# Two orders in the first attention layer: when later weight quarters are fetched, and where the second norm stands in the output projection

## The chip, the cores and the metric

The kernel runs on the eight cores of one Trainium2 chip. Every core runs the same program on one of eight sequences; no core talks to another. The metric is the device time of the slowest core in microseconds, the median of several runs. The profile is of one execution, on its slowest core (core 7).

## The reference, cut to what matters

Two transformer layers, each x = x + attention(layernorm(x)) and then x = x + ffn(layernorm(x)). The change touches the first layer's attention alone, a causal attention whose score of a query and a key is a second-order Taylor polynomial of exp(q.k/4) and not a softmax:

```python
x = x + _L0_attn_ref(_layernorm(x), Wq, Wk, Wv, Wo)   # 16 heads, q and k of 16 features, v of 64
A = jnp.tril(einsum(taylor_exp(q), taylor_exp(k)))    # 1 + s + s*s/2 for every query and key
y = (A @ v) / A.sum(-1)
out = y.transpose(0, 2, 1, 3).reshape(b, l, 1024) @ Wo
x = x + _L0_ffn_ref(_layernorm(x), ...)               # its layernorm is the second norm below
```

A core holds one sequence: 2048 tokens of 1024 features, 16 tiles of 128 tokens.

## The kernel before, in words

Four stages follow each other: `emit_l0attn`, `emit_l0ffn`, `emit_l1attn`, `emit_l1ffn`. Each has a block in which the five engines run their own instruction lists and meet through semaphores; x stays in SBUF (`xs`) for the whole kernel. The change is in `emit_l0attn` and in the list that orders it, `a0_order`.

**The start.** SP issues the four loads of x (L281, four tiles each) and behind them the 0.5 KB vector `qb` (L284). POOL issues the first quarter of the projection weights (L252), writes constants, signals them (`cst`, L270) and then issues the other three weight quarters (L272). Behind these, POOL waits until the projections are done (L273), and then loads `wo` (L274) and the first weights of the FFN (L276). The quarters are stored as f32 and become bf16 on the way. VectorE takes the statistics of the first four tiles, ScalarE normalises them, TensorE transposes them (L81), ScalarE evicts the transposes (L87).

**The list.** `a0_order` writes one list that TensorE, ScalarE and VectorE all walk through, each doing its own part of an item:

- P: one of 17 pieces of a quarter's projections (q and k at L318, v at L325), which VectorE evicts (L465, L470). L465 adds `qb` to q and k, so its first run waits for that load. After a group of four tiles VectorE prepares the next group's norm (L443).
- S: scores of one unit (two heads, 512 queries, 128 keys; L340), squared by ScalarE (L415); on the diagonal VectorE applies the triangular mask (L483).
- V: values and denominators (L357, L361). S of the next pair of units stands ahead of V of this one.
- E: the end of a column of 512 queries: ScalarE takes the reciprocal of the denominators (L422, L424), VectorE writes the result `yT` (L489).
- W: half an output projection of a tile (eight matmuls, L383), added to x by VectorE (L495).
- N: statistics of the tile's second norm on VectorE (L57, L59) and its reciprocal root on ScalarE (L64, L67).
- Y: VectorE normalises the tile into `lsn`, which has two buffers (L74).
- Q: TensorE transposes the tile (L81), ScalarE evicts it to `lnT`, the FFN's input (L87).

P, W and Q share two PSUM banks in turn; an item waits until the item two places before it in this turn has been evicted (`bank_free`). Four columns of queries are worked through for each of eight pairs of heads. In the last pair, tiles become ready for the output projection four at a time, at the end of each column, and `finish` puts one tile behind each following pair of units; the last four tiles come together at the end. A tile's entry is W, W, N of that tile and then Y, Q of the tile before.

Of the kernel before, what the change touches and what calls it, by code (L numbers as in the profile page):

```python
# [15 lines left out]
NT = 16  # L16
# [130 lines left out]
def a0_order():  # L147

    units, batches = [], []
    for p in range(8):
        for c in range(4):
            js = list(range(4 * c + 4))
            for b in range(0, len(js), 2):
                batches.append((p, c, [len(units) + x for x in range(2)], b + 2 == len(js)))
                units += [(p, c, js[b]), (p, c, js[b + 1])]
    out = [("P", 0, i) for i in range(A0_PIECES)]  # L160
    out += [("S", u) for u in batches[0][2]]
    done = {g: A0_PIECES if g == 0 else 0 for g in range(5)}
    ready = []

    def finish(ti):
        out.extend([("W", ti, 0), ("W", ti, 1), ("N", ti)])
        if ti >= 1:
            out.extend([("Y", ti - 1), ("Q", ti - 1)])
    for k, (p, c, us, last) in enumerate(batches):
        if k + 1 < len(batches):  # L170
            out += [("S", u) for u in batches[k + 1][2]]
        out += [("V", u) for u in us]
        g = p // 2
        if last:
            out.append(("E", 4 * p + c))
        if g < 3:
            due = ((k % 40 + 1) * A0_PIECES + 39) // 40
            while done[g + 1] < due:
                out.append(("P", g + 1, done[g + 1]))
                done[g + 1] += 1  # L180
        if p == 7:
            if last:
                ready += range(4 * c, 4 * c + 4)
            if ready and k + 1 < len(batches):
                finish(ready.pop(0))
    for ti in ready:
        finish(ti)
    return units, out + [("Y", NT - 1), ("Q", NT - 1)]


def emit_l0attn(nc, p, xs, ident, x_in, w0_d, wo_d, qb_d, w_d, acc, lnT_next, wgu, wgu_d, w_gu):
    units, order = a0_order()
    users = [it for it in order if it[0] in "PWQ"]
    bank = {it: n for n, it in enumerate(users)}
    turn = {it: sum(x[0] == it[0] for x in users[:n]) for n, it in enumerate(users)}
    diag = {u: n for n, u in enumerate(u for u, (_, c, j) in enumerate(units) if j >= 4 * c)}

    with contextlib.ExitStack() as es:
# [6 lines left out]
        def sem(name):  # L205
            return es.enter_context(nc.semaphore(p + name))
# [28 lines left out]
        l_x = [sem(f"x{g}") for g in range(4)]  # L235
# [13 lines left out]
        with nc.Block() as blk:  # L249
            @blk.gpsimd  # L250
            def _(g):
                g.dma_start(w0[:, 0, :, :], w0_d[0, :, :, :]).then_inc(wq[0], 16)  # L252
                g.memset(eps[:, :], 2e-12)
                g.memset(N1.rstd[:, NT:NT + 1], LN_EPS)
                g.memset(N2.rstd[:, NT:NT + 1], LN_EPS)
                g.memset(ident[:, :], 1.0)
                g.memset(ones[:, :], 1.0)
                g.memset(c128[:, :], 128.0)
                g.memset(ew[:, :], 0.0)
                g.memset(triu[:, :], 1.0)  # L260
                g.memset(step[:, :], 1.0)
                g.drain()
                g.memset(ew[:, 15:16], 1.0)
                g.affine_select(ident[:, :], ident[:, :], [[1, 128]], ALU.is_equal, 0.0,
                                channel_multiplier=-1)
                g.affine_select(triu[:, :], triu[:, :], [[1, 128]], ALU.is_ge, 0.0,
                                channel_multiplier=-1)
                g.affine_select(step[:, :], step[:, :], [[1, NT]], ALU.is_ge, 0.0,
                                base=-1, channel_multiplier=-1)
                g.drain().then_inc(cst, 1)  # L270
                for q in range(1, 4):
                    g.dma_start(w0[:, q, :, :], w0_d[q, :, :, :]).then_inc(wq[q], 16)  # L272
                g.wait_ge(s_pj, A0_PIECES * 4)  # L273
                g.dma_start(wo[:, :, :], wo_d).then_inc(s_wo, 16)  # L274
                for c in range(3):
                    g.dma_start(wgu[:, c, :, :, :], wgu_d[c, :, :, :, :]).then_inc(w_gu[c], 16)  # L276
# [16 lines left out]
            def _(t):  # L293
                t.wait_ge(cst, 1)
                for it in order:
                    if it[0] == "P":
                        _, g, i = it
                        n = bank[it]
                        if g == 0 and i == 0:
# [64 lines left out]
                    elif it[0] == "E":  # L364
                        pr, c = it[1] // 4, it[1] % 4
                        later = step[:, 4 * c:4 * c + 4].unsqueeze(2).broadcast_to([16, 4, 128])
                        for h in range(2):
                            vc = 64 * (2 * (pr % 2) + h)
                            t.matmul(yy[64 * h:64 * (h + 1), :], vs[:, pr // 2 % 2, vc:vc + 64],
                                     later, start=False, stop=True)  # L370
                        for h in range(2):
                            mm = t.matmul(dn[64 * h:64 * (h + 1), :], c128[:, :],
                                          later, start=False, stop=True)
                        mm.then_inc(s_ch, 1)
                    elif it[0] == "W":
                        _, ti, n2 = it
                        n = bank[it]
                        if ti == 0 and n2 == 0:
                            t.wait_ge(s_wo, 16)
                        bank_free(t, n)  # L380
                        t.wait_ge(s_y, 29 + ti // 4)
                        for j in range(ND):
                            mm = t.matmul(pj[:, n % 2, :], yT[:, j, 128 * ti:128 * (ti + 1)],  # L383
                                          wo[:, j, 512 * n2:512 * (n2 + 1)],
                                          start=(j == 0), stop=(j == ND - 1))
                        mm.then_inc(s_wp, 1)
                    elif it[0] == "Q":
                        n = bank[it]
                        bank_free(t, n)
                        norm_pe_transpose(t, N2, lsn, ident, as_tiles(pj[:, n % 2, :]), it[1])  # L390
# [1111 lines left out]
```

## Time and profile before

| | |
|---|---|
| median of 3 runs | 2496.49 us (2494.23 to 2497.75) |
| the profiled execution | 2493.66 us |
| its span, core 7 | 2492.1 us |
| spans of the eight cores | 2476.6 to 2492.1 us |
| mean granted TensorE clock, core 7 | 0.880 |
| TensorE busy | 2018.5 us (81%) |
| VectorE, ScalarE, GpSimd busy | 1164.5, 1087.2, 28.7 us |
| the output projection of this stage | 580 to 771 us of the span |

The profile names engines PE (TensorE), PEld (its weight loads), DVE (VectorE), ACT (ScalarE), POOL (GpSimd) and SP. Times are counted from the first instruction of the core. A line of code is written L383; a helper's line covers all its uses, so the tile names tell them apart (`a0pj` is the PSUM pair of the projections, `a0lsn` the normalised tile). A group's busy time counts overlapping matmuls once, while a matmul's own duration runs from its start to its modelled end. A granted clock of 1.00 is 2.4 GHz, 0.50 is 1.2 GHz.

### The profile page before, as it was taken

What the parts mean: (1) busy time and instruction counts of PE and PEld (TensorE: products, weight loads), DVE (VectorE), ACT (ScalarE), POOL (GpSimd) and SP (SyncE); (2) the same over time, 40 slices, a digit from 0 to 9 for tenths busy, and PEclk for the clock granted to TensorE, in tenths of its full rate; (3) what the DMA queues carried; (4) which work ended last, traced back from release to release, by engine and by line L of the source; (5) the groups of instructions that cost most, each with busy time, mean ns of one, the idle gap of its engine ahead of it and who ended that gap; (6) DMA issues with size and microseconds to landing.
All of it is one profiled execution on the core that took longest, in us unless ns stands there. A gap on an engine that the chain in (4) does not pass through costs nothing. (4 is left out here: it accounts for less than half of the span.)

```text
span 2492.1 us, 34819 instructions; the slowest of 8 cores (2476.6 to 2492.1 us)
## 1 busy us (share of the span) xinstructions
PE 2018.5 (81%) x12314; PEld 933.5 (37%) x12314; DVE 1164.5 (47%) x2056; ACT 1087.2 (44%) x1961; POOL 28.7 (1%) x72
## 2 busy tenths in 40 slices
PE   2688787887668999599984788877789289997999
PEld 1433333322223444244432344443444144434444
DVE  2322444523333552152224566666565758885442
ACT  1456555564331110011001377777663667884331
POOL 0000000000000000000000000000000000000000
PEclk8699988877788999799996888988889589998999
DMA  8000333330005771472001100000010122223222
GB/s 202 1 1 8 133 131 128 143 60 1 0 1 128 228 218 52 77 207 47 1 9 26 26 10 10 10 10 10 2 35 1 69 102 77 73 72 135 102 102 85
DMA packets 60071, 170.09 MB, mean 68 GB/s; under 512 B 3840, under 2 KB 36608, under 8 KB 48896
## 3 DMA queue, kind: packets, MB, share of 16 engines
q1 hardware_dynamic: 53536, 134.31, 15.7%
q0 software_dynamic: 6368, 33.56, 8.1%
q8 instruction: 105, 1.72, 0.3%
q14 instruction: 62, 0.51, 0.1%
HBM read 167.85 MB, written 33.55 MB: 81 GB/s over the span
## 5 line engine op out<-in xcount | busy, mean ns | idle before, releaser
L626 PE MATMUL f0R<-lnT,wgu 128*128 128x512 bf16 x1536 | 335.6, 382 | 27.5 <-DMA wgu<-f0wgu_d 27.5
L415 ACT ACTIVATE a0bq<-a0S 128x1024 bf16<-128x1024 f32 (+1 forms) x320 | 266.4, 895 | 186.3 <-PE a0S L340 186.0
L626 PEld LDWEIGHTS f0R<-lnT,wgu 128*128 128x128 bf16 x1536 | 151.2, 99 | 211.6 <-issue 33.0
L1274 PE MATMUL g1hp<-g1q1T,g1t 128*128 128x512 bf16 x1024 | 225.6, 381 | 6.0 <-DVE g1a L1394 4.5
L1298 PE MATMUL g1hp<-g1t,g1q1T 128*128 128x512 fp8e4 x1024 | 222.9, 381 | 1.8 <-ACT g1q1T L1349 1.8
L657 ACT ACTIVATE f0si<-f0R 128x1024 bf16<-128x1024 f32 x48 | 49.1, 1023 | 387.2 <-PE f0R L626 387.1
L357 PE MATMUL a0y<-a0bq,a0vv 128*64 128x512 bf16 (+3 forms) x640 | 134.0, 414 | 50.9 <-ACT a0bq L415 20.3
L1064 ACT ACTIVATE a1pt<-a1T 128x768 bf16<-128x768 bf16 (+2 forms) x152 | 118.3, 785 | 116.5 <-PE a1T L944 106.6
L676 DVE TENSOR_TENSOR f0hT<-f0si,f0R 128x1024 bf16<-128x1024 bf16 x48 | 58.6, 1222 | 225.7 <-PE f0R L626 225.7
L880 PE MATMUL a1pj<-a1lnT,a1wqk 128*128 128x512 bf16 x512 | 152.8, 455 | 5.8 <-ACT a1lnT L140 5.8
L1274 PEld LDWEIGHTS g1hp<-g1q1T,g1t 128*128 128x128 fp8e4 x1024 | 98.6, 98 | 132.8 <-issue 20.1
L1298 PEld LDWEIGHTS g1hp<-g1t,g1q1T 128*128 128x128 bf16 x1024 | 100.6, 98 | 123.8 <-issue 4.2
L340 PE MATMUL a0S<-a0qT,a0kT 32*128 32x512 bf16 (+3 forms) x640 | 110.4, 390 | 32.6 <-ACT a0bq L415 28.0
L361 PE MATMUL a0d<-a0bq,a0ones 128*64 128x512 bf16 (+3 forms) x640 | 129.8, 405 | 0.0
L1349 ACT ACTIVATE g1q1T<-g1a 128x1024 bf16<-128x1024 int32 x64 | 67.7, 1057 | 121.5 <-DVE g1a L1417 119.1
L642 PE MATMUL f0R<-f0wdA,f0hT 128*128 128x512 bf16 x512 | 115.7, 379 | 0.0
L944 PE MATMUL a1T<-ident,a1pp 128*128 128x128 bf16 x744 | 69.4, 234 | 54.2 <-DVE a1yT L1141 48.2
L1041 ACT ACTIVATE a1pp<-a1S,a1nm 128x192 bf16<-128x192 f32 x248 | 104.6, 422 | 13.5 <-DVE a1nm L1107 11.9
L1391 DVE SCALAR_TENSOR_TENSOR g1a<-g1hp,g1cs,g1a 128x2047 f32<-128x2047 f32 x32 | 75.2, 2350 | 57.4 <-ACT g1a L1329 57.4
L1417 DVE TENSOR_TENSOR g1a<-g1q1T,g1a 128x1024 int32<-128x1024 bf16 x64 | 75.6, 1222 | 51.6 <-DMA g1q1T<-hs_scr 48.4
L693 DVE SCALAR_TENSOR_TENSOR xs<-f0R,xs 128x1024 f32<-128x1024 f32 x32 | 39.2, 1225 | 123.9 <-PE f0R L642 123.9
L1044 ACT ACTIVATE a1pp<-a1S,a1nm 128x128 bf16<-128x128 f32 x248 | 92.2, 372 | 0.0
(189 smaller groups left out, 2988.5 us busy)
## 6 DMA issues: line engine op xcount, KB each, us to landing
a0wst<-g1w_d SPq DMA_DIRECT2D x32, 1024.0 KB, 5.3
f0wst<-g1w_d SPq DMA_DIRECT2D x32, 1024.0 KB, 6.2
hs_scr<-g1hsp SPq DMA_DIRECT2D x32, 512.0 KB, 3.2
g1q1T<-hs_scr SPq DMA_DIRECT2D x8, 2048.0 KB, 9.2
wgu<-f0wgu_d POOLq DMA_DIRECT2D x24, 512.0 KB, 6.5
xs<-x SPq DMA_DIRECT2D x4, 2048.0 KB, 37.7
t_scr<-f0wt SPq DMA_DIRECT2D x32, 256.0 KB, 2.7
g1t<-t_scr SPq DMA_DIRECT2D x2, 4096.0 KB, 12.8
```

The lines of the kernel that those rows point to most:

```text
L340: mm = t.matmul(sS[:, u % 2, h, n0:512], kT[a:a + 32, pr // 2 % 2, 128 * j:128 * (j + 1)], qT[a:a + 32, pr // 2 % 2, 512 * c + n0:512 * (c ...
L357: t.matmul(yy[64 * h:64 * (h + 1), n0:512], vv[:, pr // 2 % 2, j, vc:vc + 64], bq[:, u % 4, h, n0:512], start=(j == 0), stop=False)
L361: mm = t.matmul(dn[64 * h:64 * (h + 1), n0:512], ones[:, :], bq[:, u % 4, h, n0:512], start=(j == 0), stop=False)
L415: s.activation(bq[:, u % 4, :, n0:512], sS[:, u % 2, :, n0:512], AF.Square).then_inc(s_sq, 1)
L626: mm = t.matmul(R[:, k % 4, 512 * n2:512 * (n2 + 1)], wgu[:, cc % 3, x, j, :], lnT[:, j, t0 + 512 * n2:t0 + 512 * (n2 + 1)], start=(j == 0 ...
L642: mm = t.matmul(R[:, k % 4, 512 * n2:512 * (n2 + 1)], hT[:, c, 128 * ti:128 * (ti + 1)], wd[:, 512 * n2:512 * (n2 + 1)], start=(c == 0), s ...
L880: mm = t.matmul(pj[:, n % 2, :], wqk[:, a % 2, int(kind == "k"), j, :], lnT[:, j, 512 * c:512 * (c + 1)], start=(j == 0), stop=(j == ND - 1))
L1041: s.activation(pp[:, m % 2, u, lo:lo + 192], sS[:, m % 2, u, 0:192], AF.Exp, bias=nm[:, m % 2, 0, u:u + 1], accum_out=den[:, m % 2, 0, u:u ...
L1044: act = s.activation(pp[:, m % 2, u, 256:384], sS[:, m % 2, u, 192:320], AF.Exp, bias=nm[:, m % 2, 1, u:u + 1], accum_out=den[:, m % 2, 1, ...
L1064: s.activation(pt[:, b % 2, lo:hi], tq[:, b % 2, lo:hi], AF.Copy).then_inc(s_ev, 1)
L1274: mm = t.matmul(hc[:, c % 2, 512 * n4:512 * (n4 + 1)], t1[:, j, 128 * c:128 * (c + 1)], q1T[:, j, 512 * n4:512 * (n4 + 1)], start=(j == 0) ...
L1298: mm = t.matmul(hp[:, dslot[ti % 4], 512 * n2:512 * (n2 + 1)], hsq[:, e % 2, c, 128 * tc:128 * (tc + 1)], t2[:, c, 512 * n2:512 * (n2 + 1) ...
```

## The change

In `a0_order`, an entry of `finish` for tile i becomes Y of tile i-1, both W of tile i, Q of tile i-2, N of tile i; the list's end gets the transposes that are left. In POOL's list, a wait for the last of the four loads of x stands ahead of the three later weight quarters. No instruction of the computing engines and no transfer is added or taken away.

```diff
--- before.py
+++ after.py
@@ -163,9 +163,12 @@
     ready = []
 
     def finish(ti):
-        out.extend([("W", ti, 0), ("W", ti, 1), ("N", ti)])
         if ti >= 1:
-            out.extend([("Y", ti - 1), ("Q", ti - 1)])
+            out.append(("Y", ti - 1))
+        out.extend([("W", ti, 0), ("W", ti, 1)])
+        if ti >= 2:
+            out.append(("Q", ti - 2))
+        out.append(("N", ti))
     for k, (p, c, us, last) in enumerate(batches):
         if k + 1 < len(batches):
             out += [("S", u) for u in batches[k + 1][2]]
@@ -185,7 +188,7 @@
                 finish(ready.pop(0))
     for ti in ready:
         finish(ti)
-    return units, out + [("Y", NT - 1), ("Q", NT - 1)]
+    return units, out + [("Q", NT - 2), ("Y", NT - 1), ("Q", NT - 1)]
 
 
 def emit_l0attn(nc, p, xs, ident, x_in, w0_d, wo_d, qb_d, w_d, acc, lnT_next, wgu, wgu_d, w_gu):
@@ -268,6 +271,7 @@
                 g.affine_select(step[:, :], step[:, :], [[1, NT]], ALU.is_ge, 0.0,
                                 base=-1, channel_multiplier=-1)
                 g.drain().then_inc(cst, 1)
+                g.wait_ge(l_x[3], 16)
                 for q in range(1, 4):
                     g.dma_start(w0[:, q, :, :], w0_d[q, :, :, :]).then_inc(wq[q], 16)
                 g.wait_ge(s_pj, A0_PIECES * 4)
```

## Rows read from the trace of the kernel before

**Rows 1.** Timeline, 0 to 100 us: start, duration, engine, instruction [idle before <-releaser].
```profile
35.66 5.56 PE L318 MATMUL a0pj<-a0lnT,a0w 128*128 128x512 bf16 x16 [1.26 <-ACT a0lnT L87]
...
56.38 0.75 DVE L465 TENSOR_SCALAR a0qT<-a0pj,a0qb 128x512 bf16<-128x512 f32 x1 [21.66 <-DMA a0qb<-a0qb_d]
...
57.28 5.02 PE L325 MATMUL a0pj<-a0w,a0lnT 128*128 128x256 bf16 x32 [16.06 <-DVE a0qT L465]
...
63.01 0.15 DVE L443 SCALAR_TENSOR_TENSOR a0nb<-a0n1mv,a0n1rstd 128x4 f32<-128x4 f32 x1
...
72.46 5.93 PE L318 MATMUL a0pj<-a0lnT,a0w 128*128 128x512 bf16 x16 [1.54 <-ACT a0lnT L87]
...
78.23 3.66 PE L325 MATMUL a0pj<-a0w,a0lnT 128*128 128x256 bf16 x32
...
82.60 0.15 DVE L443 SCALAR_TENSOR_TENSOR a0nb<-a0n1mv,a0n1rstd 128x4 f32<-128x4 f32 x1
```

**Rows 2.** Lines 281 and 272: issues (first to last), time to landing.
```profile
L281 SPq DMA_DIRECT2D xs<-x x4: 435/493/12137, 1.1 to 2.6; - x4
...
DMA to landing us min/median/max: 17.2/37.7/53.4
...
L272 POOL DMA_DIRECT2D a0w<-a0w_d x3: 535/548/574, 18.7 to 19.8; - x3
...
DMA to landing us min/median/max: 13.4/20.9/28.9
```

**Rows 3.** Busy time by stretches: engines, granted clock, DMA share, GB/s.
```profile
18.00:24.00 6.00, 0.00 (x0) 0.00 (x0) 5.36 (x11) 0.00 (x0) 1.79 (x5) 1.00 1.00 322
24.00:48.00 24.00, 9.60 (x48) 5.04 (x48) 5.95 (x14) 10.67 (x13) 0.00 (x0) 0.97 1.00 202
```

**Rows 4.** The waits, 580 to 771 us: total, times, longest.
```profile
PE a0pj L81 <- DVE a0lsn L74: 50.6, 15, 3.4
```

**Rows 5.** The timeline of the output projection's last tiles, from 757 us.
```profile
757.54 1.01 PE L81 MATMUL a0pj<-ident,a0lsn 128*128 128x128 bf16 x8 [3.38 <-DVE a0lsn L74]
...
758.34 6.05 PE L383 MATMUL a0pj<-a0wo,a0yT 128*128 128x512 bf16 x16
...
764.50 0.69 DVE L495 TENSOR_TENSOR xs<-a0pj,xs 128x512 f32<-128x512 f32 x1 [1.74 <-PE a0pj L383]
...
766.82 1.68 DVE L74 TENSOR_SCALAR a0lsn<-xs,a0n2mv,a0n2rstd 128x1024 bf16<-128x1024 f32 x2
...
767.31 0.20 ACT L67 ACTIVATE a0n2rstd<-a0n2rstd 128x1 f32<-128x1 f32 x1
```

**Rows 6.** The timeline of its first tiles, 588 to 609 us.
```profile
588.24 3.63 PE L383 MATMUL a0pj<-a0wo,a0yT 128*128 128x512 bf16 x16
...
595.18 0.61 PE L81 MATMUL a0pj<-ident,a0lsn 128*128 128x128 bf16 x8 [3.31 <-DVE a0lsn L74]
...
596.80 1.72 ACT L415 ACTIVATE a0bq<-a0S 128x1024 bf16<-128x1024 f32 x2
...
597.93 0.43 DVE L483 SCALAR_TENSOR_TENSOR a0bq<-a0bq,a0triu 128x256 bf16<-128x256 bf16 x1 [2.89 <-ACT a0bq L415]
...
598.19 4.22 PE L383 MATMUL a0pj<-a0wo,a0yT 128*128 128x512 bf16 x16
...
608.33 4.27 PE L383 MATMUL a0pj<-a0wo,a0yT 128*128 128x512 bf16 x16
```

**Rows 7.** Stretches around the output projection, columns as in rows 3.
```profile
580.00:771.00 191.00, 129.36 (x608) 50.59 (x608) 65.83 (x112) 55.78 (x88) 0.00 (x0) 0.77 0.00 1
781.00:830.00 49.00, 49.00 (x229) 22.21 (x227) 20.69 (x18) 7.16 (x7) 1.59 (x3) 1.00 0.93 219
```

**Rows 8.** The timeline, 125 to 131 us: the second quarter's first projection.
```profile
129.93 1.46 PE L318 MATMUL a0pj<-a0lnT,a0w 128*128 128x512 bf16 x3
```

**Rows 9.** Groups by line, 580 to 771 us: busy, mean, idle before.
```profile
L383 PE MATMUL a0pj<-a0wo,a0yT 128*128 128x512 bf16 x256 | 78.0, 473 | 10.6 <-DVE a0yT L489 10.6
...
L81 PE MATMUL a0pj<-ident,a0lsn 128*128 128x128 bf16 x128 | 13.4, 270 | 50.6 <-DVE a0lsn L74 50.6
```

## The prediction

> **What bounds the kernel now.** The change lies in the first of four stages, so I read that stage and not the shares of the whole. I began with the timeline of its start [rows 1], since the added wait stands there. TensorE has computed its first projection from 35.66 us on; VectorE could evict it, but sits idle 21.66 us until 56.38 for the 0.5 KB vector qb, and TensorE's next piece (L325) follows at 57.28. Later groups of four tiles have no such hole: there L325 starts 5.77 us after L318 (72.46 to 78.23), here 21.62.
>
> Then I asked what qb waits for. It is issued on SP's queue behind the four loads of x (512 tokens of 1024 f32, 2.10 MB each). The first of these lands at 1.1 + 17.2 = 18.3 us, the last at 2.6 + 53.4 = 56.0, just ahead of qb; the three later weight quarters, issued from 18.7 us on, land 13.4 to 28.9 us after their issue [rows 2]. The table by stretches shows the price of sharing: 322 GB/s while x moves nearly alone (18 to 24 us), 202 GB/s while the weights move too (24 to 48 us) [rows 3]. So the weights, which nobody needs yet, hold back x and with it qb.
>
> For the second edit I read the chain of waits of the output projection, 580 to 771 us: 15 times TensorE waits for the normalised tile, 50.6 us in all and at most 3.4 [rows 4]. The timeline shows why. After a tile's last matmul VectorE adds the residual, takes statistics and only then normalises the tile before it (L74), for which TensorE's transposes (L81) stand waiting 3.38 us [rows 5]. Between tiles the attention of the last heads runs, with the same stop [rows 6]. TensorE is busy 129.36 of 191 us there at a mean granted clock of 0.77 [rows 7].
>
> **The change part by part.**
> *Weights after x.* The wait goes in POOL's queue behind the constants' signal, so nobody's start moves. Behind it stand the three issues themselves, then the wait for the projections and with it the loads of wo and the first FFN weights, which that later wait holds anyway. The three quarters' issue moves from 18.7 us to where x has landed. From 18.3 us, 6.29 MB of x are left; at 322 GB/s that is 19.5 us, so x lands at 37.8, and qb (now within 0.4 us of it) at about 38.2. VectorE must have evicted the first projection (about 0.75 us) before TensorE can go on at 35.66 + 5.77 = 41.43, so qb may land until 40.6: it is in time, the wait goes whole, and TensorE's own piece is late next. The norm of the next group (L443) came 4.37 us after L325 in the second group (78.23 to 82.60), so it starts at 45.80 and not at 63.01: 17.2 us. Nothing better is in reach, as TensorE's start at 35.66 hangs on x's first load, which lands before the moved issues. The other end: if x runs at 202 GB/s all the same, it needs 31.1 us, lands at 49.4, and the gain is 56.38 less about 49.8, 6.6 us. I take 17.2, as the 322 is this transfer's own row. Everything behind hangs on this chain, and I let it shift whole.
> The quarters themselves cost nothing: the cover is the projections of the first quarter. The second is wanted at 129.93 us [rows 8], 112.7 after the shift; issued at 37.8 and landing 28.9 us later at worst, it is there at 67. If that cover were gone, each microsecond of lateness would be one of TensorE's.
>
> *Order of the output projection.* On TensorE the transposes move from tile i-1 to tile i-2, on ScalarE so does their eviction, now ahead of the rsqrt of tile i; on VectorE the normalisation moves ahead of tile i's adds. No instruction and no transfer is added or removed; the PSUM banks alternate as before. The 15 waits go, as the normalisation stands one tile's matmuls earlier: -50.6 us.
> What is late next. First, VectorE normalises tile i right after its statistics, and now waits for ScalarE's rsqrt. From the last add's end (764.50 + 0.69 = 765.19) to the end of the second normalisation (766.82 + 1.68 = 768.50) are 3.31 us [rows 5], and two adds of 0.69 with their gaps (1.5) close the ring: 4.8 us a tile, under TensorE's 6.05 + 1.01 at 1.2 GHz and just over its 3.63 + 0.61 at 2.4 GHz [rows 5, 6]. Where the next scores need the triangular mask, ScalarE's squares (1.7) and a mask (0.43, with its wait some 0.7) enter: 7.2 us, against some 5.8 that TensorE needs at 2.4 GHz for its 4.24 and about 1.5 of scores and values (the last 38 us of the term below, over 18 rounds, at its ratio). Both only cut what the clock may give: 3 tiles by 0.6 and 2 by 1.4, 5 us. Second, where a column of attention ends and the next projection waits for it (three times inside this stretch), ScalarE's squares now stand behind the rsqrt of a tile just projected; I put 1.5 us on each, an estimate from the 2.3 us between last add and rsqrt's end [rows 5] less TensorE's transposes and scores in that time: +4.5 us.
> *Clock.* The projections take 78.0 us for 256 matmuls, 4.88 a tile; a tile takes 3.63 us at 2.4 GHz and 6.05 at 1.2 [rows 5, 6, 9]. The low stretches follow TensorE's stops, and the stops go. Upper end: high everywhere but behind the four waits for attention, 12 x 3.63 + 4 x 6.05 = 67.8, 10 us less; transposes 16 x 0.61 against 13.4, 4 less; the remaining 38 us of scores and values by the same ratio of 3.63 to 4.88, 10 less; together -24, of which the ring takes 5: -19. Lower end, 1.2 GHz throughout: 16 x 6.05 is 19 more, the transposes 3, the rest 9: +31. The nearest row is the stretch after 781 us, where TensorE never stops and the clock reads 1.00 [rows 7]; but the waits for attention stay. I take half of the upper end, -9.
> Sum of the second edit: -50.6 + 4.5 - 9 = -55.
>
> The granted clock of 0.77 here, against 1.00 where TensorE runs through [rows 7], is what the clock term rests on. The Trainium skill (TensorE: Matmul & The Clock Gate, section HAM oscillation) says that matmul bursts broken by idle gaps start each at half clock; by that the whole -19 would come, the trace agrees as far as those two rows go, and it is the second case below. The same page (section Seeing it yourself) speaks against it: a limiter takes a die to 13/16 once three of its cores run dense matmuls; by that the clock would give next to nothing here (3.63 x 16/13 = 4.47 a tile), and the sum would be -63 and not -72. The rows do not show it: 229 matmuls in 49 us with eight cores at work are 214 ns each [rows 7].
>
> **Sum.** -17.2 - 55 = -72.2 us. The profiled execution took 2493.7 us, 2.8 under the median of 2496.5, so 2421.5 there and 2424.3 beside the median.
>
> **The rivals.**
> *The clock comes back whole* (second edit -50.6 + 4.5 - 19 = -65): 2414. For it, 1.00 behind 781 us; against it, the four waits that stay.
> *The clock stays at 1.2 GHz* (-50.6 + 4.5 + 31 = -15): 2464. For it, the last four tiles, all at 6.05 [rows 5]; against it, 3.63 right after an unbroken stretch [rows 6].
> *x is no faster alone* (first edit -6.6): 2435.
> *The order does not do what it says:* TensorE waits as long as now for something else, say the add that frees the transposes' bank and now stands behind the normalisation. Then only -17.2 is left: 2479. Against it, the ring of 4.8 to 7.2 us.
> *Slower: the ring becomes the bound.* VectorE's normalisation now stands before the adds, which release TensorE's banks, and behind ScalarE's rsqrt. Should the ring take in another round of squares on each side of the rsqrt (two of 1.7) and the transposes' eviction (1.0), it would be 11.6, and with 0.7 for a second mask 12.3 against today's 10.14 a tile [rows 6]: 15 x 2.2 = 33, less 17.2, is 2512. It decides from 11.3 us a tile on. Against it, ScalarE's busy time is 55.78 of 191 us [rows 7], so its queue is rarely backed up.
>
> **How the numbers follow.** Forecast 0.58, clock whole 0.15, clock low 0.10, x no faster 0.10, order without effect 0.04, slower 0.03. The forecast with a clock term from 0 to -19 spans 2414 to 2433. Leaving out 0.17 (clock low, no effect, slower), the range reaches from just under the second case, 2411, to x no faster together with an unchanged clock, 2444. About 0.2% (5 us) is what a measurement of this kernel can tell from no change; every case but the last is faster by more, so faster 0.95, same 0.02, slower 0.03.
>
> **What would show it.** Right: L465's first start near 39 us with no wait for qb's transfer; L325 near 41.4 and L443 near 45.8; some 320 GB/s until x has landed, weights behind it; no stop of L81 for L74 in the middle of the output projection; 191 us from the first output matmul to the stage's end shrunk to about 136, with a granted clock above 0.77. Wrong: VectorE still waiting for qb behind 41 us; L383 or L81 waiting for the adds as long as it now waits for L74; a stage clock under 0.7; or a later stage that grows by what the first one gave.

## The result and the profile after

The changed kernel takes 2411.58 us (median of four runs) beside 2495.36 of the kernel before: a ratio of 0.966, 95% interval 0.9641 to 0.9679, or 80 to 90 us faster. The forecast was 2424.3 with a range from 2411 to 2444: the direction was right, and the size was not. One of the four runs was disturbed on one die; the three others have a median of 2410.4, just below the range. In the profiled executions 2493.66 us became 2412.75, 80.9 less, and about the same stands at the later marks: the first FFN matmuls start at 690.2 and not 771.5 (81.3), the last stage's first statistics at 1859.7 and not 1940.6 (80.9). All of the gain is made in the first stage and none of it is given back.

The start, in the timeline of the changed kernel (its slowest core, core 6, where no other is named; start, duration, engine, line, instruction, idle before and releaser). Four lines were added above, so L318 is L322 now, L325 is L329, L443 is L447, L465 is L469 and L383 is L387:

```profile
35.86 5.97 PE L322 MATMUL a0pj<-a0lnT,a0w 128*128 128x512 bf16 x16 [1.26 <-ACT a0lnT L87]
...
36.66 1.64 POOL L276 DMA_DIRECT2D a0w<-a0w_d  x3 [18.61 <-DMA xs<-x]
...
39.55 0.75 DVE L469 TENSOR_SCALAR a0qT<-a0pj,a0qb 128x512 bf16<-128x512 f32 x1 [7.08 <-PE a0pj L322]
...
41.67 3.66 PE L329 MATMUL a0pj<-a0w,a0lnT 128*128 128x256 bf16 x32
...
46.04 0.15 DVE L447 SCALAR_TENSOR_TENSOR a0nb<-a0n1mv,a0n1rstd 128x4 f32<-128x4 f32 x1
```

These answer to [rows 1]: VectorE evicts the first projection at 39.55 us and waits for TensorE alone, L329 follows at 41.67 (57.28 before), L447 at 46.04 (63.01). POOL stands 18.61 us for x and issues the weights at 36.66. The four loads of x and the three weight quarters, issue to landing, beside [rows 2]:

```profile
L285 SPq DMA_DIRECT2D xs<-x x4: 418/498/11617, 1.1 to 2.6; - x4
...
DMA to landing us min/median/max: 17.4/26.2/33.5
...
L276 POOL DMA_DIRECT2D a0w<-a0w_d x3: 535/547/574, 36.7 to 37.7; - x3
...
DMA to landing us min/median/max: 10.7/17.4/22.4
```

The last of x lands at 2.6 + 33.5 = 36.1 us (56.0 before), the last quarter at 37.7 + 22.4 = 60.1, long before TensorE's second quarter (129.93 in the kernel before). Busy time by stretches (PE, PEld, DVE, ACT, POOL, granted clock, DMA share, GB/s), beside [rows 3, 7]:

```profile
18.00:24.00 6.00, 0.00 (x0) 0.00 (x0) 5.19 (x11) 0.00 (x0) 0.05 (x1) 1.00 1.06 342
24.00:36.00 12.00, 4.18 (x33) 3.22 (x34) 6.05 (x15) 10.50 (x13) 0.00 (x0) 1.00 0.95 330
...
561.60:690.20 128.60, 102.80 (x599) 43.93 (x607) 64.67 (x112) 56.40 (x88) 0.21 (x2) 0.87 0.00 1
...
561.10:690.10 129.00, 104.49 (x609) 44.05 (x609) 64.67 (x112) 56.41 (x88) 0.22 (x2) 0.87 0.00 1
```

x now moves at 342 and 330 GB/s up to its end, where x and the weights together had 202. The third line is the output projection, first output matmul to first FFN matmul, on core 6, whose trace lacks ten matmul records; the fourth is the same on core 7 of this execution, where none is missing, and what follows is read there. The stage takes 129.0 us for 191, TensorE is busy 104.49 us for 129.36, and the clock is 0.87 for 0.77. So TensorE stands still 24.5 us instead of 61.6 (37 less), and does the same work in 25 us less. The waits in the stage on core 7 (total, times, longest), beside [rows 4]:

```profile
PE a0pj L387 <- DVE a0yT L493: 12.8, 4, 5.2
...
DVE a0lsn L74 <- ACT a0n2rstd L67: 9.1, 11, 0.8
...
PE a0S L344 <- ACT a0bq L419: 5.5, 4, 2.3
...
PE a0pj L81 <- DVE xs L499: 2.7, 4, 1.9
PE a0pj L81 <- DVE a0lsn L74: 2.6, 1, 2.6
```

and the groups by line (busy us, mean ns, idle before), beside [rows 9]:

```profile
L387 PE MATMUL a0pj<-a0wo,a0yT 128*128 128x512 bf16 x256 | 66.7, 420 | 13.7 <-DVE a0yT L493 12.8 <-DVE xs L499 0.8 <-issue 0.2
...
L81 PE MATMUL a0pj<-ident,a0lsn 128*128 128x128 bf16 x128 | 9.7, 219 | 5.5 <-DVE xs L499 2.7 <-DVE a0lsn L74 2.6
```

The 50.6 us for L74 are down to one wait of 2.6, at the very end. New stops stand in their place: scores that wait 5.5 us for ScalarE's squares, transposes that wait 2.7 us for an add, and 12.8 us in place of 10.6 at the four waits for attention. The projections take 66.7 us for 78.0. The last tiles, on core 6, beside [rows 5]:

```profile
674.42 0.61 PE L81 MATMUL a0pj<-ident,a0lsn 128*128 128x128 bf16 x8 [0.29 <-DVE xs L499]
...
675.21 3.61 PE L387 MATMUL a0pj<-a0wo,a0yT 128*128 128x512 bf16 x15 [0.19 <-issue]
...
677.41 0.81 DVE L74 TENSOR_SCALAR a0lsn<-xs,a0n2mv,a0n2rstd 128x1024 bf16<-128x1024 f32 x1 [0.83 <-ACT a0n2rstd L67]
678.14 1.48 DVE L499 TENSOR_TENSOR xs<-a0pj,xs 128x512 f32<-128x512 f32 x2
```

The last three projections run at 2.4 GHz (3.61 us each at a granted clock of 1.00, 6.05 before), the next one starts right behind the transposes, and VectorE normalises 0.8 us after its own statistics, as foreseen.

### The profile page after: what moved, and what is told of

The parts are those of the page before. It is cut to its first block and busy times, and to the rows that moved or that the text cites. A ratio compares the mean times of both kernels' runs of the same rounds, so it can differ in the third digit from the quotient of the medians.

```text
span 2411.2 us, 34668 instructions; the slowest of 8 cores (2396.4 to 2411.2 us)
## 1 busy us (share of the span) xinstructions
PE 1968.7 (82%) x12162; PEld 926.4 (38%) x12314; DVE 1163.3 (48%) x2056; ACT 1088.2 (45%) x1961; POOL 28.7 (1%) x72
## 3 DMA queue, kind: packets, MB, share of 16 engines
q1 hardware_dynamic: 53536, 134.31, 17.2%
## 5 line engine op out<-in xcount | busy, mean ns | idle before, releaser
L680 DVE TENSOR_TENSOR f0hT<-f0si,f0R 128x1024 bf16<-128x1024 bf16 x48 | 58.6, 1221 | 225.7 <-PE f0R L630 225.7
L884 PE MATMUL a1pj<-a1lnT,a1wqk 128*128 128x512 bf16 x474 | 138.2, 445 | 15.2 <-issue 8.4
## 6 DMA issues: line engine op xcount, KB each, us to landing
g1t<-t_scr SPq DMA_DIRECT2D x2, 4096.0 KB, 12.8
```

Source lines behind the costliest of these rows:

```text
L884: mm = t.matmul(pj[:, n % 2, :], wqk[:, a % 2, int(kind == "k"), j, :], lnT[:, j, 512 * c:512 * (c + 1)], start=(j == 0), stop=(j == ND - 1))
```

## The experiments

All ratios are against the kernel before on the same chip, with the 95% interval in brackets. "Stage" is from the first output matmul to the first FFN matmul.

**One edit at a time.** First the wait alone, in the kernel before:

```diff
                 g.drain().then_inc(cst, 1)
+                g.wait_ge(l_x[3], 16)
                 for q in range(1, 4):
```

> Only the wait ahead of the later weight quarters, in the kernel before; the output projection in its old order. If the two edits add up and the first is worth what its own chain shows (L443 17.0 us earlier, first scores 18.0 us earlier), this runs 17 to 19 us under the kernel before, at about 2477 us, with the output projection still 190 us long. Rival: the shift of the start brought the change of clock in the output projection; then the projection's stage is shorter here too and the gain is well over 20 us.

Measured: 0.9933 (0.9919 to 0.9946), 17 us. Its stage, by stretches:

```profile
563.80:754.70 190.90, 129.36 (x608) 50.56 (x609) 65.49 (x112) 55.77 (x88) 0.20 (x1) 0.77 0.00 1
```

190.9 us and a clock of 0.77, as before: the earlier start does nothing for the output projection. The rival falls.

Then the order alone, the changed kernel without that wait:

```diff
-                g.wait_ge(l_x[3], 16)
```

> Only the new order of the output projection, in the kernel before; the weights issued as before, so VectorE waits for qb until 56 us. If the edits add up, the stage from the first output matmul to the first FFN matmul shrinks from 191 us to about 129, and the time is 62 to 66 us under the kernel before, at about 2431 us. Rival: the order's gain leans on the earlier start; then it is under 55 us.

Measured: 0.9765 (0.9751 to 0.9779), 58.6 us. That is less than the 62 to 66 expected; the rival (under 55) lies just outside the interval, which reaches from 55 to 62. What settles it is the stage, as long and as fast as in the changed kernel though the start is the old one (core 6):

```profile
578.20:707.20 129.00, 104.50 (x609) 44.15 (x609) 64.67 (x112) 56.40 (x88) 0.25 (x2) 0.87 0.00 1
```

The two apart make 75 us; the changed kernel, run once more beside other runs:

> The changed kernel itself, beside the next three on one chip. 80 to 85 us under the kernel before on this chip; the sum of the two single edits measured apart was 75 (16.7 and 58.6), within their intervals, so no more than 5 us should be left for the two together.

gave 0.9678 (0.9664 to 0.9693), 80 us. The edits add up to within what these intervals leave.

**Is it the weights, or only qb?** The kernel before with qb's load ahead of x's, the weights as they were:

```diff
             def _(sp):
+                sp.dma_start(qb[:, :], qb_d).then_inc(cstd, 16)
                 for g in range(4):
...
-                sp.dma_start(qb[:, :], qb_d).then_inc(cstd, 16)
```

> The kernel before with the 0.5 KB load of qb moved ahead of the four loads of x on SP's queue; the weight quarters are issued as before and share with x. If the weights cost time only through qb, VectorE evicts the first projection at 39 us, L325 starts near 41.4, and the gain is that of the wait alone, 15 to 18 us (the last quarter of x, landing at 56, is wanted only in the fourth group). Rival: x itself, landing at the shared rate, stops VectorE's statistics in the third or fourth group; then L325 still starts near 41 but the gain by the first scores is 8 us or less.

Measured: 0.9931 (0.9914 to 0.9947), the gain of the other edit. The timeline of its start, and the landing of x:

```profile
38.67 0.75 DVE L465 TENSOR_SCALAR a0qT<-a0pj,a0qb 128x512 bf16<-128x512 f32 x1 [4.30 <-PE a0pj L318]
...
40.12 3.66 PE L325 MATMUL a0pj<-a0w,a0lnT 128*128 128x256 bf16 x32
...
44.49 0.15 DVE L443 SCALAR_TENSOR_TENSOR a0nb<-a0n1mv,a0n1rstd 128x4 f32<-128x4 f32 x1
...
49.18 1.29 DVE L57 BATCH_NORM_STATS2 a0n1st<-xs 128x6 f32<-128x512 f32 x2 [4.54 <-DMA xs<-x]
...
L282 SPq DMA_DIRECT2D xs<-x x4: 421/500/10987, 1.5 to 3.0; - x4
...
DMA to landing us min/median/max: 16.4/36.5/51.9
```

L325 starts at 40.12 though the last of x lands only at 3.0 + 51.9 = 54.9 us. VectorE does wait 4.54 us for x ahead of the third group's statistics, but these are done at 55.5, while TensorE is still at the second group's projections (53.77 to 59.75). So the slower x held nobody up that mattered; the price of the shared transfers was paid through qb alone.

**Is it the stop, or the clock behind it?** The kernel before, with matmuls that nobody reads in TensorE's stop:

```diff
+FILL = 14
...
                         bank_free(t, n)
+                        for _ in range(FILL):
+                            t.matmul(pj[:, n % 2, :], yT[:, 0, 0:128], wo[:, 0, 0:512],
+                                     start=True, stop=True)
                         norm_pe_transpose(t, N2, lsn, ident, as_tiles(pj[:, n % 2, :]), it[1])
```

> The kernel before with 14 extra matmuls of 512 columns ahead of every transposition of the second norm, into the PSUM bank that the transposes then overwrite; nobody reads their results. They run while TensorE would stand still for the normalised tile (3.4 us; 14 matmuls are 3.0 us at 2.4 GHz and 6.0 at 1.2). The waits for the normalisation stay in the order, only TensorE no longer stops. If its stops are what lowers the clock, the stage's granted clock rises from 0.77 to 0.9 or more, an output projection of a tile takes about 3.6 us and not 4.9, and although nothing else is gained the kernel gets 10 to 24 us faster (about 2478 us). Rival: the clock in this stage is set by something else, such as the chip's load; then the projections stay at 4.9 us a tile and the time is that of the kernel before or more.

Measured: 0.9926 (0.9901 to 0.9951), 18 us faster although TensorE does more. The stage by stretches, four steps of one tile, and the groups by line (rows of core 6):

```profile
578.60:747.10 168.50, 149.27 (x833) 64.33 (x833) 65.64 (x112) 55.89 (x88) 0.24 (x2) 0.94 0.00 1
```

```profile
589.60 3.19 PE L392 MATMUL a0pj<-a0wo,a0yT 128*128 128x512 bf16 x14
...
592.14 0.79 DVE L74 TENSOR_SCALAR a0lsn<-xs,a0n2mv,a0n2rstd 128x1024 bf16<-128x1024 f32 x1
...
593.08 0.61 PE L81 MATMUL a0pj<-ident,a0lsn 128*128 128x128 bf16 x8 [0.29 <-DVE a0lsn L74]
...
595.08 3.63 PE L384 MATMUL a0pj<-a0wo,a0yT 128*128 128x512 bf16 x16
```

```profile
L384 PE MATMUL a0pj<-a0wo,a0yT 128*128 128x512 bf16 x256 | 65.9, 416 | 11.8 <-DVE a0yT L493 11.8
L392 PE MATMUL a0pj<-a0wo,a0yT 128*128 128x512 bf16 x224 | 51.0, 379 | 0.0
...
L81 PE MATMUL a0pj<-ident,a0lsn 128*128 128x128 bf16 x128 | 9.7, 218 | 5.3 <-DVE a0lsn L74 5.3
```

The old dependency is all there: L392 fills the time until L74 has run. But the next projection takes 3.63 us, the clock reads 0.94, and the stage is 168.5 us, 22 under that of the kernel before. Less the 51.0 us of filler, TensorE's own work takes 98.3 us in place of 129.4. These 31 us are the clock's part by itself; the stage gains 22 of them, since the filler is some 9 us longer than the stops that it fills (TensorE stands 19.2 us for 61.5).

The opposite, the changed kernel with a stop put back:

```diff
                         bank_free(t, n)
+                        t.wait_ge(N2.st, min(it[1] + 3, NT))
                         norm_pe_transpose(t, N2, lsn, ident, as_tiles(pj[:, n % 2, :]), it[1])
```

> The changed kernel, in which TensorE also waits for the statistics of tile i before it transposes tile i-2: a stop of about 2.4 us a tile comes back without the old dependency. If a stop costs itself and the clock behind it, 15 stops give about 36 us and some 15 to 24 us of slower matmuls: 2460 to 2470 us, a stage clock near 0.78. Rival: a stop costs only itself; then the projections stay at 3.6 us a tile, the clock near 0.87 and the time under 2450 us.

Measured: 0.9869 (0.9853 to 0.9885), 48 us above the changed kernel by the difference to its repeat. The stage by stretches, the wait that was put in, and one tile:

```profile
563.40:736.40 173.00, 117.70 (x599) 46.99 (x607) 65.29 (x112) 54.92 (x88) 0.22 (x2) 0.81 0.00 1
```

```profile
PE a0pj L81 <- DVE a0n2mv L59: 39.4, 14, 4.1
```

```profile
612.96 3.40 PE L387 MATMUL a0pj<-a0wo,a0yT 128*128 128x512 bf16 x15 [0.16 <-issue]
619.07 0.81 PE L81 MATMUL a0pj<-ident,a0lsn 128*128 128x128 bf16 x8 [2.71 <-DVE a0n2mv L59]
619.81 1.03 PE L344 MATMUL a0S<-a0qT,a0kT 32*128 32x512 bf16 x4
```

The stage is 44.4 us longer than the changed kernel's (core 4, with ten matmul records missing, beside core 6, where as many are missing): TensorE stands 55.3 us for 25.8 (29.5 more), and its work takes 117.7 us for 102.8 (14.9 more). Behind a stop of 2.71 us the scores take 1.03 us (1.2 GHz) and not 0.60. A third of what these stops cost is clock. The time, 2457.4 us, came out just under the 2460 to 2470 expected, and above the rival's 2450; the split of the stage, not the total, decides for the first theory.

**Which of the two moves does it?** The transposes a tile later, the normalisation back behind the statistics:

```diff
-        if ti >= 1:
-            out.append(("Y", ti - 1))
         out.extend([("W", ti, 0), ("W", ti, 1)])
         if ti >= 2:
             out.append(("Q", ti - 2))
         out.append(("N", ti))
+        if ti >= 1:
+            out.append(("Y", ti - 1))
```

> The changed kernel with the normalisation of tile i-1 back behind the statistics of tile i; only the transposes stay a tile later. If the lag of the transposes alone takes the stop away, TensorE finds the normalised tile ready as before, VectorE no longer waits for ScalarE's rsqrt (9.1 us of such waits in the changed kernel), and the time is 0 to 4 us under the changed kernel. Rival: the early normalisation is what took the stop away; then TensorE waits some 3 us a tile for L74 again and the time is 30 us or more above the changed kernel.

and the normalisation earlier, the transposes of tile i-1 as they were:

```diff
-        if ti >= 2:
-            out.append(("Q", ti - 2))
+        if ti >= 1:
+            out.append(("Q", ti - 1))
...
-    return units, out + [("Q", NT - 2), ("Y", NT - 1), ("Q", NT - 1)]
+    return units, out + [("Y", NT - 1), ("Q", NT - 1)]
```

> The changed kernel with the transposes of tile i-1 behind the projection of tile i, as before the change; only the normalisation stands earlier. It ends about 3.3 us after the last add of tile i-1, while the projection of tile i still runs for 3.6 us, so one of the two moves should be enough: within 4 us of the changed kernel, with small waits of L81 for L74 where masks or squares lie in between. Rival: both moves are needed; then TensorE waits 1 to 2 us a tile for L74, the clock sinks again, and the time is 20 to 40 us above the changed kernel.

Measured: 0.9672 (0.9652 to 0.9692) and 0.9706 (0.9677 to 0.9735), beside 0.9678 of the changed kernel; stages of 127.1 and 129.4 us beside 129.0. The waits of the first:

```profile
PE a0pj L81 <- DVE a0lsn L74: 3.2, 2, 2.9
...
PE a0pj L81 <- DVE xs L499: 1.1, 1, 1.1
```

and of the second:

```profile
DVE a0lsn L74 <- ACT a0n2rstd L67: 9.1, 11, 0.8
...
PE a0pj L81 <- DVE a0lsn L74: 3.4, 1, 3.4
...
PE a0pj L81 <- DVE xs L499: 2.7, 5, 1.4
```

Either move takes the stop away alone, and both rivals fall; the changed kernel does it twice. The second is 7 us slower by its ratio, more than the 4 expected, though the intervals meet. Only the second pays for it with VectorE's waits for the rsqrt, as the changed kernel does.

**The stops that came instead.** The rsqrt of tile i behind the squares of the next scores, at the head of the next tile's entry ("R" is what ScalarE did at "N"; the list's end gets its last one):

```diff
         if ti >= 1:
-            out.append(("Y", ti - 1))
+            out.extend([("R", ti - 1), ("Y", ti - 1)])
...
```

> The changed kernel with ScalarE's rsqrt of tile i moved to the next tile's entry, behind the squares of the next scores; VectorE's statistics stay. In the changed kernel the squares stand behind the rsqrt, TensorE's scores wait 5.5 us for them and the four waits for attention grew from 10.6 to 13.7 us. If that order is the cause, the scores' waits fall under 1 us and the four waits to about 11, and the time is 4 to 8 us under the changed kernel. Rival: the later rsqrt delays the normalisation and the adds behind it, TensorE waits for the adds instead, and the time is that of the changed kernel or above.

Measured: 0.9659 (0.9642 to 0.9675), and in a repeat

> The run named split beside split_lag on one chip: a stage of 122 us against 129 of the changed kernel, a ratio to the kernel before of 0.964 to 0.967.

0.9658 (0.9644 to 0.9673). The repeat's waits:

```profile
DVE a0lsn L74 <- ACT a0n2rstd L67: 15.0, 12, 1.9
...
PE a0pj L387 <- DVE a0yT L493: 11.8, 4, 3.7
...
PE a0S L344 <- ACT a0bq L419: 2.7, 5, 0.7
```

Scores wait 2.7 us for 5.5, the waits for attention are 11.8 for 12.8 (the 13.7 of the expectation are core 6's, with records missing), and the stage is 122 us on all eight cores, 7 less: the order of rsqrt and squares caused a part of these waits, not all, since under 1 us was expected for the scores. VectorE now waits 15.0 us for the rsqrt; with the normalisation behind the statistics as well,

> The run named split with the normalisation of tile i-1 back behind the statistics of tile i as well (as in lag_only): ScalarE's rsqrt stands behind the next squares and VectorE no longer waits for it (15 us of waits in split). If VectorE's queue sets anything in split, the stage from the first output matmul to the first FFN matmul goes from 122 us to 118 to 120, and the time is 1 to 3 us under split. Rival: those waits are in nobody's way; the stage stays at 122 us.

it is 0.9648 (0.963 to 0.9666) and a stage of 119 us, as expected, so those waits did hold the stage up. By time the changed kernel and these two cannot be told from each other, as the intervals meet; the stages of their traces (129, 122 and 119 us) can.

Last, the same with filler at the four waits for attention, the stops that stay:

```diff
                         bank_free(t, n)
+                        if ti % 4 == 0 and n2 == 0:
+                            for _ in range(11):
+                                t.matmul(pj[:, n % 2, :], yT[:, 0, 0:128], wo[:, 0, 0:512],
+                                         start=True, stop=True)
                         t.wait_ge(s_y, 29 + ti // 4)
```

> The run named split_lag with 11 extra matmuls of 512 columns ahead of the first output projection behind each column of attention, into the PSUM bank that the projection then overwrites; nobody reads their results. TensorE stands there 2.5 to 3.7 us, four times, and the projection behind runs 5.1 to 6.1 us a tile. If these stops too lower the clock, the four projections fall to about 3.6 us and the stage from 119 us to 110 to 113; the time is 4 to 9 us under split_lag. Rival: the clock there has sunk before the stop, in the attention itself; then the four projections stay above 5 us and the stage at 119 us.

Measured: 0.9599 (0.9561 to 0.9636), the lowest ratio of the series, though its interval touches that of the run before it. The stage is 115 us, 4 less than there and not the 110 to 113 expected; the ratios lie 12 us apart, and where the rest comes from is not shown. One such place in its timeline, and its projections as a group:

```profile
618.39 2.55 PE L389 MATMUL a0pj<-a0wo,a0yT 128*128 128x512 bf16 x11
621.58 3.61 PE L393 MATMUL a0pj<-a0wo,a0yT 128*128 128x512 bf16 x16 [0.64 <-DVE a0yT L499]
...
L393 PE MATMUL a0pj<-a0wo,a0yT 128*128 128x512 bf16 x256 | 57.9, 379 | 3.8 <-DVE xs L505 2.0 <-DVE a0yT L499 1.8
```

All 256 matmuls take 57.9 us, 3.62 a tile, and no tile is slower. At three of the four places the filler itself runs in 2.55 us, at 2.4 GHz, so the clock had not sunk before the stop and the rival falls. Ahead of tile 0 the rival holds: there the filler takes 4.63 us, so the clock was low already.

## Why the prediction was wrong in size, and where it was right

*The start: right in every step.* L465 was put near 39 us (39.55), L325 at 41.4 (41.67), L443 at 45.80 (46.04): 17.0 us for a predicted 17.2, and 17 measured alone. The rate of 322 GB/s for x alone held (342 and 330). What I did not ask is whether x had to be faster at all; with qb first it need not be. And 202 GB/s beside 322 does not mean that the transfers as a whole got slower. The queues of the kernel before, 24 to 48 us (q0 is the weights, q1 is x; packets, MB, share of the engines' time):

```profile
q0 software_dynamic: 416, 3.03, 73.8%
q1 hardware_dynamic: 456, 1.83, 26.1%
```

The weights are counted as they land, in bf16. In the f32 in which they are stored, the 3.03 MB are 6.06, and with x's 1.83 that is 7.9 MB in 24 us, about 329 GB/s (an estimate from these rows): x moved slower because most of the engines' time went to the weights.

*The waits: right in kind, too large.* The sum had -50.6 for the 15 waits and +4.5 at the attention's ends, so TensorE should stand 46.1 us less. It stands 37 us less. The attention's ends cost 2.2 more, under my 4.5; but the scores' wait for the squares (5.5 us, where no tile follows and ScalarE is still at the rsqrt) was missing from the list of what is late next, as were 2.7 us for an add, which I had under the clock's deduction for the ring, and the 2.6 us of the last tile.

*The clock: this is the step that failed.* The mechanism was right, the term was mis-sized: "I take half of the upper end, -9" measured -25 in the changed kernel, all of the upper end of -24 and without its deduction for the ring. The run with filler gave the same work back 31 us. My reason for the half was that the four waits for attention stay. They had been counted in the upper end already (6.05 us for the projection behind each), so they were deducted twice; and by the time of the second projection the clock is back, as the 3.63 us in [rows 6] showed. With -19 there the forecast would have been 2414, the case to which I gave 0.15. The two errors, 9 us too much for the waits and 16 too little for the clock, leave the 7 by which the second edit was undersized (62 us of stage for 55). The rest of the difference between 72 and 84 is within what the runs leave open: the repeat gave 80.

Two readings behind that term were wrong as well. Of the last four tiles in the kernel before, three took 6.05 us and the first 5.30. And 6.05 us is not a tile at 1.2 GHz throughout: the granted clock is 0.50 from 760 to 762 us and 0.80 from 762.5 to 764.4, so the last matmuls of the tile ran at the high level. The lower end of +31, and with it the case of a low clock, was set too small; nothing measured depends on it.

On the rivals: *the clock comes back whole* is what happened. The Trainium skill (TensorE: Matmul & The Clock Gate, section HAM oscillation) says that matmul bursts broken by idle gaps start at half clock. The trace agrees, with 0.94 in the filled stage against 0.77 and 3.63 us against 6.05 a tile. The same page of the Trainium skill (section Seeing it yourself) has a limiter to 13/16 of the clock once three cores of a die run dense matmuls. The stages compared here do not show it: with all eight cores at it, the last run's projections take 3.62 us a tile from first to last, 226 ns a matmul, where 13/16 of full clock would make 4.47 us (an estimate from 3.63). A row of this record does show it, though not in such a stage. In the trace of the run with the order alone, these are the FFN's matmuls from 800 to 850 us, first on core 0 and then on core 6:

```profile
800.00:850.00 50.00, 50.00 (x192) 20.78 (x191) 21.88 (x18) 6.14 (x6) 1.58 (x3) 0.81 0.68 194
...
800.00:850.00 50.00, 50.00 (x233) 22.72 (x232) 26.79 (x23) 7.17 (x7) 1.58 (x3) 1.00 0.76 222
```

A granted clock of 0.81 fits 13/16, and core 0 does 192 matmuls in the time in which core 6 does 233. The prediction's 229 matmuls in 49 us show that a core can run free of it, not that it never comes.

The clock at 1.2 GHz, an unchanged x, an order without effect and the ring as the bound all fall; in the last tiles the ring is 4.7 us a tile (674.42 to 679.08), for 4.8 predicted.

## What to carry to other kernels

A stop of TensorE costs itself and the slower matmuls behind it: here 25 us of clock came back with 37 us of stops, so price a removed wait with the clock that comes back, and count the stops that stay once. Ask of a late transfer who waits for it: a half-kilobyte vector behind eight megabytes on one queue held the start for 17 us, and putting it first would have done as well as holding back the weights. Where one of two engines has to be a step ahead, try moving either alone, which was enough here; look then at what the in-order third engine now does first.

## What the runs showed of the hardware that was not expected

Matmuls without a reader made a kernel faster: 224 of them in the stops of the kernel before took 18 us off its time, and 44 at the attention's ends took 4 us off the stage of a kernel that had few stops left. The weights that become bf16 on the way cost the transfers by their size as stored: 3.03 MB landed in bf16 took 73.8% of the engines' time, 1.83 MB of x 26.1%. The last of the three quarters lands 22.4 us after its issue when x is done, 28.9 beside it.
